# Token tiles of 128 rows with a remainder shared by four images, and a down product laid out by tokens, in a fused image-and-text transformer layer

## Chip, cores and metric

The kernel runs on one core of a Trainium2 chip, in one launch. The metric is the device time of the launch in microseconds (us), which is to go down. TensorE multiplies matrices, VectorE (DVE), ScalarE (ACT) and GpSimd (POOL) work on elements, SyncE (SP) issues the transfers. In the profile PE is TensorE's matmul row and PEld its loads of the stationary operand.

## The reference

The input is 64 images of 3 x 224 x 224 pixels and for each image 77 text tokens of 256 values. All is fp32.

```
h    = patches(x) @ W_embed + b_embed + pos_embed     # 196 patches of 16x16x3 per image
h    = concat(h, txt)                                 # 273 tokens x 256
n    = layernorm(h)
q, k, v = n Wq^T, n Wk^T, n Wv^T                      # one head of 256
y    = softmax(q k^T) v + n
h    = h + y / norm(y)
n2   = layernorm(h)
h    = h + (silu(n2 wg^T) * (n2 wu^T)) wd^T           # hidden 768, weights int32 / 127
```

## The kernel before

**Numbers.** Products on TensorE take fp32r operands. A value is split into a high part, rounded by ACT, and a low part, which DVE or POOL gets by subtraction. A product is three matmuls (high x high, low x high, high x low: `mm3`, lines 501 to 503). The int weights of the feed-forward have no low part, so its products are two matmuls (`mm_int`, 620 and 621). A transpose is a matmul with the identity as moving operand, into one of two PSUM banks `tp` ("transposing"), which ACT and DVE then empty.

**Tiles.** The 273 tokens of an image are three tiles of 98, 98 and 77 rows (T = 3). With tokens in the free dimension a matmul has 274 columns. Per image these are on TensorE: the projection by Wq^T Wk (`project`, 12 matmuls), the scores (`scores`, 18), the probabilities times x (`weigh`, over three tiles of keys, 18), that times Wv (`attend`, 18 of 256 columns), gate and up (24 each, six chunks c of 128 hidden values), down (`down`, 24; the output has the channels in the partitions). Transposes: x and z (`transpose_tokens`, 555), probabilities (595), the embedding (547), the output of down back to token rows (`transpose_down`, 672), and pixels (`fill`, 524). The patches of two images are embedded together (`embed`, 36 matmuls of 392 columns a pair).

**Order.** The kernel is a software pipeline written out by hand for each engine, with counting semaphores between them. A slot handles the attention of image n, the feed-forward of image m = n - 1, the start of image n + 1 (embedding, statistics, x_norm, `transpose_x`, `project`) and the end of image n - 2 (`transpose_down` and `finish`). Odd and even slots have different orders; two slots are one round of the loop (a pair of images). Each engine runs its own list strictly in order. On PE a slot is: scores 0, `transpose_z`, further scores, gate 0, up 0, then transposes of probabilities between gates and ups, weigh, gate 3, up 3, attend, `transpose_x`, the last gates and ups, project for n + 1, down for m. PE goes on to `scores` when both halves of the projection are split (`proj_split`), to `transpose_z` when z is done (`normed`), and in `down` takes chunk c when POOL has split it (`hid_split`).

**The chain behind attention.** DVE forms y from attend (1178), ACT its squares with a row sum (932), POOL the inverse norm (`inverse_norm`, 414), DVE h_mid (`add_normed`, 1186), its statistics (1193, 1199), POOL 1/std (380, 383), DVE z_norm (`normalise_z`, 1206), and PE transposes it in the next slot. POOL takes in the same queue the low parts of hid (`hid_lo`, 419) and of x (`x_lo`, 409), and x_norm (403). SP loads pixels and text and stores the results.

Of the kernel before, what the change touches and what calls it, by code (L numbers as in the profile page):

```python
# [12 lines left out]
P = 128  # L35
# [4 lines left out]
def fusion_layer(nc, x, txt, w_embed, b_embed, pos_embed, wq, wk, wv, w_gate, w_up, w_down, out):  # L40
# [9 lines left out]
    half_rows = patches // 2  # L50
    ROWS = (half_rows, half_rows, text)
    TOKEN0 = (0, half_rows, patches)
    T = len(ROWS)
    DC = dim // P
    HC = hidden // P
    TEXT_LOADED = 16
    STORES = 2 * 16
# [20 lines left out]
    ODD_USES = ("z0", "z1", "probs0", "probs1", "probs2", "h", "out0",  # L78
              "out1", "fill0", "x0", "x1", "fill1", "fill2")
    EVEN_USES = ("z0", "z1", "out0", "h", "probs0", "probs1", "probs2",  # L80
              "fill3", "out1", "fill4", "fill5", "x0", "x1")
# [4 lines left out]
    USES = {ODD: left(ODD_USES), EVEN: left(EVEN_USES), FIRST: left(EVEN_USES, "out", "z"),  # L86
            SECOND: left(ODD_USES, "out"),
# [3 lines left out]

# [12 lines left out]

# [11 lines left out]

    SPLITS = {kind: left(names, "out", "h") for kind, names in USES.items()}
# [3 lines left out]
    class Slot:  # L121

        def __init__(self, kind, k):
            self.kind, self.k = kind, k
# [3 lines left out]
            self.outs = kind not in (FIRST, SECOND)  # L128
# [11 lines left out]
        def his(self, name):  # L140

            return self.k * HI_BODY + HI_START[self.kind] + SPLITS[self.kind].index(name) + 1

    with ExitStack() as ctx:
# [7 lines left out]

            return sb(name + "_hi", shape, F32R), sb(name + "_lo", shape, F32R)

# [10 lines left out]
        pos = sb("pos_bias", [half_rows, 2, dim])  # L165
        bias = sb("bias_rows", [half_rows, dim])
        ident = sb("identity", [P, P])
        eps = sb("eps", [P, T])
        neg_half = sb("minus_half", [P, T])
        h = [sb(f"h{i}", [half_rows, T, dim]) for i in range(2)]  # L170
        xn = [sb(f"x_norm{i}", [half_rows, T, dim]) for i in range(2)]
        xT = split("x_T", [P, DC, wide])
        tT = split("xw_T", [P, DC, tokens])
        xs = split("x_split", [half_rows, T, dim])
        uT = split("probs_x_T", [P, DC, tokens])
        embT = sb("embedding_T", [P, DC, PAIR, patches])
        downT = sb("down_T", [P, DC, tokens])
        probs = sb("probs", [half_rows, T, tokens])
        pT = split("probs_T", [half_rows, T, wide])
        y = sb("y", [half_rows, T, dim])  # L180
        ysq = sb("y_squared", [half_rows, T, dim])
        h2_both = sb("h_mid", [P, 2, T, dim])
        h2 = [h2_both[0:half_rows, i] for i in range(2)]
        z = sb("z_norm", [half_rows, T, dim])
        zT = split("z_T", [P, DC, wide])
        th = [sb(f"tanh{i}", [P, tokens]) for i in range(2)]
        ga = [sb(f"gated{i}", [P, tokens]) for i in range(2)]
        hid = [sb(f"hid{i}", [P, tokens]) for i in range(HIDS)]
        hidT = split("hid_T", [P, HC, wide])
        res_both = sb("result", [P, 2, T, dim])  # L190
        res = [res_both[0:half_rows, i] for i in range(2)]

        assert 2 * T * dim == DC * hidden
        wstage = [h2_both[:].rearrange("p a t d -> p (a t d)"), sb("w_stage", [P, DC * hidden])]
        wint = res_both[:].rearrange("p a t d -> p (a t d)").bitcast(I32)
        stats = [sb(f"bn{i}", [half_rows, T, 6]) for i in range(2)]
        mv = [sb(f"mean_var{i}", [half_rows, T, 2]) for i in range(2)]
        var_eps = [sb(f"var_eps{i}", [half_rows, T]) for i in range(2)]
        rstd = [sb(f"rstd{i}", [half_rows, T]) for i in range(2)]
        nmax = sb("minus_max", [half_rows, T])  # L200
        den = sb("denominator", [half_rows, T])
        rden = sb("one_over_denominator", [half_rows, T])
        neg_mean = sb("minus_mean", [half_rows, T])
        shift = sb("minus_mean_rstd", [half_rows, T])
        neg_one = sb("minus_one", [P, T])
        ssq = sb("y_square_sum", [half_rows, T])
        lo_max = sb("w_lo_max", [P, T])
        lo_any = sb("w_lo_any", [P, 2])
        lo_flag = sb("w_lo_flag", [1, 1], I32)
        rnorm = sb("one_over_norm", [half_rows, T])  # L210
# [7 lines left out]

# [12 lines left out]
        stored = [sem(f"stored{i}") for i in range(2)]  # L231
        transposed = sem("transposed")
        tp_hi = sem("transposed_hi")
        tp_split = sem("transposed_split")
        embedded = sem("embedded")
        emb_out = sem("emb_out")
        bn_done = [sem(f"bn_done{i}") for i in range(2)]
        mv_done = [sem(f"mv_done{i}") for i in range(2)]
        eps_done = [sem(f"eps_done{i}") for i in range(2)]
        rstd_done = [sem(f"rstd_done{i}") for i in range(2)]  # L240
        normed = [sem(f"normed{i}") for i in range(2)]
        projected = sem("projected")
# [1237 lines left out]
```

## Time and profile before

| | |
|---|---|
| time, median of 3 runs | 1731.65 us (1728.97 to 1732.3) |
| span of the profiled execution | 1730.1 us, the only figure given for its own time |
| PE busy | 1644.1 us, 95% |
| PEld busy | 1600.7 us, 93% |
| DVE busy | 1397.9 us, 81% |
| ACT busy | 1036.3 us, 60% |
| POOL busy | 731.8 us, 42% |
| transfers | 66.05 MB, 38 GB/s |

The span runs from the first to the last instruction. The busy time of PE is a union of records that overlap, since a matmul starts before the one ahead has left the array. So the duration of one matmul says little of its cost: the distance from one start to the next does. One round of the loop, two images, takes about 51.3 us.

### The profile page before, as it was taken

Reading aid. Unit: us, or ns where it says so; the run is one execution under the profiler, and the core shown is the slowest. Engines: PE = TensorE matmul, PEld = TensorE weight load, DVE = VectorE, ACT = ScalarE, POOL = GpSimd, SP = SyncE. Lnnn points to the kernel's source line nnn. Section 1 sums busy time; section 2 is a strip of 40 time slices with the busy share of each in tenths; the row PEclk is TensorE's granted clock in tenths of the full one; section 3 lists DMA queues with packets and bytes.
Section 4 is the critical chain, followed back from the end, with each engine's and each line's share of the span. In section 5 each row is a group of like instructions: output and inputs, shape, how many; then the busy total and the mean of one; then the engine's idle time right before and its main releaser. Section 6 shows DMA issues by size and latency. Waiting matters only on the chain.

```text
span 1730.1 us, 42090 instructions
## 1 busy us (share of the span) xinstructions
PE 1644.1 (95%) x12912; PEld 1600.7 (93%) x12912; DVE 1397.9 (81%) x3478; ACT 1036.3 (60%) x2957; POOL 731.8 (42%) x1238
## 2 busy tenths in 40 slices
PE   5689999999999999999999999999999999999997
PEld 4589999999999999999999999999999999999986
DVE  3568889888888888888988888888888888888885
ACT  3356666666566665666665666666666666566653
POOL 0225345434444444444543534543444444444452
PEclk9789999999999999999999999999999999999999
DMA  5101111101111101111110111110111110111000
GB/s 157 31 4 46 43 38 44 43 10 44 43 38 44 44 21 32 44 39 42 44 34 18 44 43 38 44 43 11 44 43 38 44 44 21 31 44 41 12 16 21
DMA packets 31628, 66.05 MB, mean 38 GB/s; under 512 B 2892, under 2 KB 28658, under 8 KB 28914
## 3 DMA queue, kind: packets, MB, share of 16 engines
q1 hardware_dynamic: 31602, 65.72, 14.4%
q8 instruction: 15, 0.25, 0.1%
q14 instruction: 11, 0.09, 0.0%
HBM read 47.81 MB, written 17.89 MB: 38 GB/s over the span
## 4 chain that ended last, share of the span: by engine, by line
PE 73%; DVE 18%; issue 6%; ACT 2%; DMA 1%; POOL 0%; DVEq 0%; POOLq 0%; SPq 0%; ACTq 0%
PE feed_forward L620 14%; PE feed_forward L621 13%; PE attention L501 11%; PE attention L502 11%; PE attention L503 11%; DVE h_mid L1186 8%; PE transposing L555 4%; DVE z_norm L1206 3%; PE transposing L672 3%; PE transposing L595 3%; PE transposing L524 3%; PE transposing L547 2%; ACT tanh L951 2%; DVE hid L1229 1%; DVE patches_T_lo L1141 1%
## 5 line engine op out<-in xcount | busy, mean ns | idle before, releaser
L419 POOL TENSOR_TENSOR hid_T_lo<-hid,hid_T_hi 128x273 fp32r<-128x273 f32 x384 | 277.1, 734 | 272.2 <-ACT hid_T_hi L889 272.1
L1229 DVE TENSOR_TENSOR hid<-gated,feed_forward 128x273 f32<-128x273 f32 x384 | 166.2, 433 | 96.3 <-PE feed_forward L621 80.1
L620 PE MATMUL feed_forward<-z_T_hi,w_up_T_hi 128*128 128x274 f32 x768 | 228.6, 315 | 1.3 <-DVE gated L1220 1.3
L620 PE MATMUL feed_forward<-z_T_hi,w_gate_T_hi 128*128 128x274 f32 x768 | 220.4, 305 | 0.0
L389 POOL TENSOR_TENSOR minus_mean<-mean_var,minus_one 98x3 f32<-98x3 f32 x64 | 12.3, 192 | 475.9 <-DVE mean_var L1199 475.9
L621 PE MATMUL feed_forward<-z_T_lo,w_up_T_hi 128*128 128x274 f32 x768 | 210.4, 291 | 0.0
L621 PE MATMUL feed_forward<-z_T_lo,w_gate_T_hi 128*128 128x274 f32 x768 | 210.0, 290 | 0.0
L620 PE MATMUL feed_forward<-hid_T_hi,w_down_T_hi 128*128 128x274 f32 x768 | 203.6, 297 | 2.7 <-POOL hid_T_lo L419 2.7
L889 ACT ACTIVATE hid_T_hi<-hid 128x273 fp32r<-128x273 f32 x384 | 164.5, 428 | 65.3 <-DVE hid L1229 62.3
L621 PE MATMUL feed_forward<-hid_T_lo,w_down_T_hi 128*128 128x274 f32 x768 | 199.5, 290 | 0.0
L951 ACT ACTIVATE tanh<-feed_forward 128x273 f32<-128x273 f32 x384 | 151.8, 395 | 73.3 <-PE feed_forward L621 68.5
L1220 DVE SCALAR_TENSOR_TENSOR gated<-tanh,feed_forward 128x273 f32<-128x273 f32 x384 | 167.3, 436 | 29.4 <-ACT tanh L951 20.7
L1186 DVE SCALAR_TENSOR_TENSOR h_mid<-y,one_over_norm,h 98x256 f32<-98x256 f32 (+1 forms) x192 | 159.4, 843 | 10.4 <-POOL one_over_norm L414 10.3
L409 POOL TENSOR_TENSOR x_split_lo<-x_norm,x_split_hi 98x256 fp32r<-98x256 f32 (+1 forms) x192 | 148.1, 792 | 8.3 <-ACT x_split_hi L889 8.3
L620 PEld LDWEIGHTS feed_forward<-hid_T_hi,w_down_T_hi 128*128 128x128 f32 x768 | 145.4, 189 | 4.6 <-POOL hid_T_lo L419 4.0
L620 PEld LDWEIGHTS feed_forward<-z_T_hi,w_up_T_hi 128*128 128x128 f32 x768 | 146.1, 190 | 2.1 <-DVE gated L1220 1.9
L621 PEld LDWEIGHTS feed_forward<-z_T_lo,w_up_T_hi 128*128 128x128 f32 x768 | 146.7, 191 | 0.0
L621 PEld LDWEIGHTS feed_forward<-z_T_lo,w_gate_T_hi 128*128 128x128 f32 x768 | 146.4, 191 | 0.0
L620 PEld LDWEIGHTS feed_forward<-z_T_hi,w_gate_T_hi 128*128 128x128 f32 x768 | 145.9, 190 | 0.0
L621 PEld LDWEIGHTS feed_forward<-hid_T_lo,w_down_T_hi 128*128 128x128 f32 x768 | 145.2, 189 | 0.0
L501 PE MATMUL attention<-patches_T_hi,w_embed_hi 128*128 128x392 f32 x384 | 137.2, 357 | 1.2 <-DVE patches_T_lo L1141 1.2
L1206 DVE TENSOR_SCALAR z_norm<-h_mid,mean_var,rstd 98x256 f32<-98x256 f32 (+1 forms) x192 | 130.8, 734 | 5.8 <-POOL rstd L383 2.0
(123 smaller groups left out, 5260.7 us busy)
## 6 DMA issues: line engine op xcount, KB each, us to landing
raw_pixels<-in_x SPq DMA_DIRECT2D x32, 1176.0 KB
out_h<-result SPq DMA_DIRECT2D x64, 196.0 KB
h<-in_txt SPq DMA_DIRECT2D x64, 77.0 KB
out_h<-result SPq DMA_DIRECT2D x64, 77.0 KB
w_stage<-in_L_tok_W_embed SPq DMA_DIRECT2D x1, 768.0 KB, 10.1
result<-in_L_ffn_w_gate SPq DMA_DIRECT2D x1, 768.0 KB, 9.2
result<-in_L_ffn_w_up SPq DMA_DIRECT2D x1, 768.0 KB, 4.8
result<-in_L_ffn_w_down SPq DMA_DIRECT2D x1, 768.0 KB, 4.7
```

Source lines behind the costliest of these rows:

```text
L419: nc.gpsimd.tensor_tensor(hidT[1][:, c, 0:tokens], hid[HID(m_par, c)][:, :], hidT[0][:, c, 0:tokens].bitcast(F32), ALU.subtract).then_inc( ...
L501: nc.tensor.matmul(dst, left[0], right[0], start=start, stop=False)
L502: nc.tensor.matmul(dst, left[1], right[0], start=False, stop=False)
L503: return nc.tensor.matmul(dst, left[0], right[1], start=False, stop=stop)
L620: nc.tensor.matmul(dst, weights[0], right[0], start=start, stop=False)
L621: return nc.tensor.matmul(dst, weights[0], right[1], start=False, stop=stop)
L889: nc.scalar.activation(dst, src, ACT.Copy).then_inc(signal, 1)
L951: nc.scalar.activation(th[c % 2][:, :], fb[(2 * c) % 3][:, 0:tokens], ACT.Tanh, scale=0.5 * INT_SCALE).then_inc(tanh_done, 1)
L1186: nc.vector.scalar_tensor_tensor(h2[par][0:r, t, :], y[0:r, t, :], rnorm[0:r, t:t + 1], h[par][0:r, t, :], ALU.mult, ALU.add).then_inc(h2_ ...
L1206: nc.vector.tensor_scalar(z[0:r, t, :], h2[par][0:r, t, :], mv[1][0:r, t, 0:1], rstd[1][0:r, t:t + 1], ALU.subtract, ALU.mult).then_inc(no ...
L1220: nc.vector.scalar_tensor_tensor(ga[c % 2][:, :], th[c % 2][:, :], 1.0, fb[(2 * c) % 3][:, 0:tokens], ALU.add, ALU.mult).then_inc(gated, 1)
L1229: nc.vector.tensor_tensor(hid[HID(m_par, c)][:, :], ga[c % 2][:, :], fb[(2 * c + 1) % 3][:, 0:tokens], ALU.mult).then_inc(hid_done, 1)
```

## The change

Tokens are tiled as two tiles of 128 rows (MAIN = 256) and a remainder of REM = 17 text tokens. The remainders of four images (QUAD = 4) are stacked to 68 rows (RROWS) and go together where rows are tokens. `each_slot` replaces the four loops; its body has four slots, and a slot knows its place j in the quad.

- **Scores** keep three groups of 6 matmuls; the third has 17 queries and zero columns up to 128.
- **Weigh**: the keys of the remainder are stacked three times (high, high, low probabilities at partitions 0, 32, 64 against high, low, high x), so that one matmul of 96 rows stands for three: 14 matmuls. POOL copies the 17 columns of probabilities two more times (`copy_rem_probs`), and SP stacks x by three transfers per image (`stack_x_rem`).
- **Attend**: two tiles, 12 matmuls per image. POOL gathers the remainder's columns (`gather_u_rem`), and `attend_rem` does 6 more for all four, in the slot of the fourth image. SP moves the 17 reciprocals of each image to their rows (`move_rden`).
- **Transposes**: x and probabilities get two of 128 rows and a `pick`, a matmul with 17 or 18 columns of the identity that is a product in full fp32 and not a transpose. z gets two, and one more of 68 rows in one slot of four.
- **Gate, up, tanh, gated, hid and their splits** have 256 columns in three slots of four and 324 in the fourth (the slot behind a full quad).
- **Down** is by tokens: hid is the stationary operand, w_down the moving one with 256 columns; 24 matmuls, and 12 more once in four images. `transpose_down`, ACT's copy out of PSUM and the two uses of `tp` a slot are gone; `finish` reads PSUM at the end of the same slot.
- **Squares, x split, y, h_mid, z and statistics** have two tiles, and one more of 68 rows once in four images, in the slot of the fourth image. z_norm stays on DVE.

```diff
-    half_rows = patches // 2
-    ROWS = (half_rows, half_rows, text)
-    T = len(ROWS)
+    T = 2
+    MAIN = T * P
+    REM = tokens - MAIN
+    QUAD = 4
+    RROWS = QUAD * REM
+    K_REM = COPIES * REM_PAD
+    FF_WIDE = MAIN + RROWS
...
+            def pick(dst, src, rows, first, count):
+                return nc.tensor.matmul(dst, src, ident[0:rows, first:first + count],
+                                        start=True, stop=True)
...
             def transpose_probs(n, key, use, bank):
...
+                rows, at = (P, key * P) if key < T else (K_REM, MAIN)
+                for t in range(T):
...
+                    turn(tp[bank][0:rows, t * P:(t + 1) * P], probs[:, t, at:at + rows], P)
...
+                pick(tp[bank][0:rows, MAIN:wide], probs[:, T, at:at + rows], P, 0, wide - MAIN
+                     ).then_inc(transposed, 1)
...
-                for j in range(T):
-                    done = mm3(ab[f][:, 0:wide], [q[0:ROWS[j], j, f * P:(f + 1) * P] for q in xs],
-                               [q[0:ROWS[j], j, :] for q in pT], j == 0, j == T - 1)
+                for t in range(T):
+                    mm3(ab[f][:, 0:wide], [q[:, t, f * P:(f + 1) * P] for q in xs], [q[:, t, :] for q in pT],
+                        t == 0, False)
+                nc.tensor.matmul(ab[f][:, 0:wide], x_rem[:, j, f * P:(f + 1) * P], p_rem[:, :], start=False, stop=True
+                                 ).then_inc(weighted, 1)
...
+            def attend_rem(n):
+                pe.wait_ge(u_rem_set, n + 1)
+                for f in range(DC):
+                    done = mm3(A_REM[0:RROWS, 0:dim], [u_rem[:, part, f, :] for part in range(2)],
+                               [w[:, f, :] for w in wvT], f == 0, f == DC - 1)
+                done.then_inc(attended_rem, 1)
...
+            def down_tile(dst, at, rows, m, general):
+                for c in range(HC):
+                    if at == 0:
+                        pe.wait_ge(hid_split, HC * m + c + 1)
+                    hi, lo = [q[:, c, at:at + rows] for q in hidT]
+                    nc.tensor.matmul(dst, hi, wdT[0][:, c, :], start=c == 0, stop=False)
...
+                    done = nc.tensor.matmul(dst, lo, wdT[0][:, c, :], start=False, stop=c == HC - 1)
```

The odd slot after it, on PE (the fourth image of a quad has `last_j`), and its POOL list:

```
PE:   gates(4); transpose_x f0, f1; ups(4); if last_j: attend_rem(n); gates(5); ups(5); fills(1)
      project 0 (last_j: waits y_rem_done), project 1; fills(2); down
POOL: copy_rem_probs; low(0); statistics and x_norm of n + 1; low(1); low(2); gather_u_rem
      inverse_norm(n, last_j) (last_j: waits squared_rem); low(3); low(4); low(5)
      inverse_std(1, n, last_j); x_lo of n + 1
```

ACT takes `squares_rem` ahead of tanh 5. DVE takes y of the remainder ahead of gated 5, its h_mid behind hid 5, and its statistics with the others.

## Rows read from the trace of the kernel before

**Rows 1.** The page: span, busy time by engine, chain by engine
```profile
span 1730.1 us, 42090 instructions
...
PE 1644.1 (95%) x12912; PEld 1600.7 (93%) x12912; DVE 1397.9 (81%) x3478; ACT 1036.3 (60%) x2957; POOL 731.8 (42%) x1238
...
PE 73%; DVE 18%; issue 6%; ACT 2%; DMA 1%; POOL 0%; DVEq 0%; POOLq 0%; SPq 0%; ACTq 0%
```

**Rows 2.** Windows, one round: stretch, us, PE, PEld, DVE, ACT, POOL busy, clock, DMA
```profile
1371.34:1422.66 51.32, 50.37 (x404) 49.27 (x403) 43.23 (x109) 32.01 (x92) 22.83 (x39) 1.00 0.14 38
```

**Rows 3.** Timeline of PE (start, us): down's first and last of 24, attend's second and eighteenth
```profile
1375.33 0.29 PE L620 MATMUL feed_forward<-hid_T_hi,w_down_T_hi 128*128 128x274 f32 x1
...
1378.29 0.29 PE L621 MATMUL feed_forward<-hid_T_lo,w_down_T_hi 128*128 128x274 f32 x1
...
1417.19 0.28 PE L502 MATMUL attention<-wv_T_hi,probs_x_T_lo 128*98 128x256 f32 x1
...
1419.08 0.28 PE L503 MATMUL attention<-wv_T_lo,probs_x_T_hi 128*77 128x256 f32 x1
```

**Rows 4.** Timeline of PE: groups of transposes and what follows each; four fp32 products
```profile
1391.52 0.82 PE L672 MATMUL transposing<-identity,down_T 128*98 128x128 f32 x6
1392.09 0.37 PE L620 MATMUL feed_forward<-z_T_hi,w_up_T_hi 128*128 128x274 f32 x1
1392.30 0.29 PE L621 MATMUL feed_forward<-z_T_lo,w_up_T_hi 128*128 128x274 f32 x1
...
1411.16 0.40 PE L595 MATMUL transposing<-identity,probs 98*77 98x98 f32 x3
1411.36 0.37 PE L620 MATMUL feed_forward<-z_T_hi,w_up_T_hi 128*128 128x274 f32 x1
...
1411.96 0.53 PE L524 MATMUL transposing<-identity,patch_pixels 84*128 84x84 f32 x5
1412.28 0.37 PE L620 MATMUL feed_forward<-z_T_hi,w_gate_T_hi 128*128 128x274 f32 x1
...
27.84 1.89 PE L689 MATMUL transposing<-h_mid 128*128 128x256 f32 x8
```

**Rows 5.** Timeline of PE: the three places of a round where it sits idle
```profile
1373.03 0.34 PE L503 MATMUL attention<-patches_T_lo,w_embed_hi 128*128 128x392 f32 x1
1373.72 0.39 PE L501 MATMUL attention<-x_T_hi,w_qk_hi 128*128 128x274 f32 x1 [0.35 <-DVE x_T_lo L1141]
...
1399.91 0.37 PE L620 MATMUL feed_forward<-hid_T_hi,w_down_T_hi 128*128 128x274 f32 x1
...
1403.36 0.37 PE L501 MATMUL attention<-x_T_hi,xw_T_hi 128*98 128x274 f32 x1
...
1404.83 0.29 PE L503 MATMUL attention<-x_T_lo,xw_T_hi 128*98 128x274 f32 x1
1405.64 0.30 PE L555 MATMUL transposing<-identity,z_norm 98*128 98x98 f32 x1 [0.53 <-DVE z_norm L1206]
```

**Rows 6.** Timeline of the odd slot: DVE, ACT, POOL and SP behind weigh and attend
```profile
1391.64 0.44 DVE L1141 TENSOR_TENSOR probs_x_T_lo<-attention,probs_x_T_hi 128x273 fp32r<-128x273 f32 x1
...
1398.23 1.27 DVE L1186 SCALAR_TENSOR_TENSOR h_mid<-y,one_over_norm,h 98x256 f32<-98x256 f32 x1
...
1403.21 2.29 DVE L1206 TENSOR_SCALAR z_norm<-h_mid,mean_var,rstd 98x256 f32<-98x256 f32 x3
...
1390.37 0.94 ACT L910 ACTIVATE patch_pixels<-raw_pixels 84x896 f32<-84x896 f32 x1
...
1391.21 0.40 ACT L889 ACTIVATE probs_x_T_hi<-attention 128x273 fp32r<-128x273 f32 x1
...
1397.01 0.85 POOL L414 TENSOR_TENSOR one_over_norm<-y_square_sum,minus_half 98x3 f32<-98x3 f32 x1 [1.54 <-ACT y_squared L932]
1397.82 1.41 POOL L419 TENSOR_TENSOR hid_T_lo<-hid,hid_T_hi 128x273 fp32r<-128x273 f32 x2
...
1400.83 0.32 SPq L343 DMA_DIRECT2D h<-in_txt  x1
```

More of the change, by code:

```diff
@@ L115, in fusion_layer @@
     USE_START, PER_BODY = offsets(BEFORE, USES)
-    SPLITS = {kind: left(names, "out", "h") for kind, names in USES.items()}
+    SPLITS = {kind: left(names, "h") for kind, names in USES.items()}
     HI_START, HI_BODY = offsets(BEFORE - 1, SPLITS)
@@ L184, in fusion_layer @@
[L184 to L194, printed above, removed]
@@ L348, in _, with stack_x_rem @@
[L348 to L356 removed]
+            def stack_x_rem(s):
+                if s.j == 0:
+                    after(x_rem_split, s.quad + 1)
+                for copy, part in enumerate((0, 1, 0)):
+                    sp.dma_start(x_rem[REM_PAD * copy:REM_PAD * (copy + 1), s.j, :].bitcast(F32),
+                                 xs_rem[part][REM * s.j:REM * s.j + REM_PAD, :].bitcast(F32)
+                                 ).then_inc(x_rem_loaded[s.j], 16)
@@ new lines, in slot @@
+            def slot(s):
+                if s.kind in (SECOND, ODD):
+                    after(px_moved, MOVES * (s.k + 1))
+                    sp.dma_start(raw[:, :], x_rows[bass.ds((s.k + 1) * px_rows, px_rows), :]
+                                 ).then_inc(px_loaded, 16)
+                stack_x_rem(s)
+                if s.ahead:
+                    if above_zero(T * s.n):
+                        after(h2_done, T * s.n)
+                    load_text(s.n + 1, s.m_par)
+                if s.j == 0:
+                    copy_rem(s)
+                if s.j == 1 and s.kind != ODD_LAST:
+                    after(rem_copied, 32 * (s.quad + 1))
+                    load_rem(s.quad + 1)
+                if s.ff and s.kind != SECOND:
+                    store(s.n - 2, s.par)
+                    if s.j == 1:
+                        store_rem(s.quad - 1)
+                move_rden(s)
@@ L759, in odd_slot @@
+                ups(2)
+                for f in range(DC):
+                    weigh(n, s.j, s.quad, f, s.use("probs2") + 1)
+                gates(3)
+                ups(3)
                 attend(n, 0)
-                if at.refill:
-                    fill(0, k + 1, at.use("fill0"), at.bank("fill0"))
+                fills(0)
                 attend(n, 1)
-                if at.ff:
-                    gate(m, 4, general)
-                if at.ahead:
-                    pe.wait_ge(emb_out, DC * (k + 1))
@@ L831, in even_slot @@
+                for f in range(DC):
+                    weigh(n, s.j, s.quad, f, s.use("probs2") + 1)
+                fills(4)
+                ups(3)
+                gates(4)
+                fills(5)
                 for t in range(T):
                     attend(n, t)
-                if at.ff:
-                    up(m, 4, general)
-                if at.ahead:
-                    transpose_x(n + 1, 1, 0, at.use("x0"), at.bank("x0"))
-                if at.ff:
-                    gate(m, 5, general)
-                    up(m, 5, general)
@@ L863, in pipeline, with slot @@
+                if s.ff:
+                    down(m, s.m_last, general)
+            def pipeline(general):
+                def slot(s):
+                    if s.kind != FIRST:
+                        (odd_slot if s.odd else even_slot)(s, general)
+                each_slot(pe, slot)
+                end = Slot(END, pairs, QUAD - 1, quads - 1).end
                 for f in range(DC):
-                    transpose_z(images - 1, f, end + f, (end + f) % 2)
-                for i in range(2):
-                    transpose_down(images - 2, i, end + 2 + i, (end + i) % 2)
+                    transpose_z(images - 1, True, quads - 1, f, end + f, (end + f) % 2)
@@ L867, in pipeline @@
                 pe.wait_ge(tp_split, end + 2)
                 for c in range(HC):
-                    gate(images - 1, c, general)
-                    up(images - 1, c, general)
-                for f in range(DC):
-                    down(images - 1, f, general)
-                for i in range(2):
-                    transpose_down(images - 1, i, end + 4 + i, (end + i) % 2)
-            even_slot(0, FIRST, False)
+                    gate(images - 1, c, FF_WIDE, general)
+                    up(images - 1, c, FF_WIDE, None, general)
@@ L877, in _ @@
+                down(images - 1, True, general)
+            even_slot(Slot(FIRST, 0, 0, 0), False)
             pe.wait_ge(w_lo_seen, 6)
@@ L1041, in odd_slot @@
-                if at.ahead:
-                    x_part(n + 1, 0, 0)
+                tanhs(4)
+                if s.ahead:
+                    for f in range(DC):
+                        tokens_hi(xT[0], f, tokens, s.use(f"x{f}"), s.bank(f"x{f}"))
+                if s.last_j:
+                    squares_rem(s.quad)
+                tanhs(5)
+                high(4)
+                high(5)
+                if s.ahead:
+                    x_part(n + 1, s.m_par, 0)
                     projection_hi(n + 1, 0)
```

1455 lines of the change are left out of this document (771 added, 684 removed).

## The prediction, made before the changed kernel had run

> **What bounds the kernel now.** I read the page first. PE is busy for 1644.1 of 1730.1 us and DVE for 1397.9; the chain that ended last is 73% PE and 18% DVE [rows 1]. So the kernel is bound by PE's work, with some waits for DVE's chain. Then a window of one round: 51.32 us for two images, PE 50.37, DVE 43.23, ACT 32.01, POOL 22.83, granted clock 1.00, that is 2.4 GHz [rows 2]. Nearly everything repeats at this period, so I count in fours of images (a quad, two rounds, 102.6 us before, 16 of them).
>
> The price of a matmul is the distance between starts. Down's 24 of 274 columns go from 1375.33 to 1378.29: 2.96 / 23 = 0.128 us. Attend's 256 columns go from 1417.19 to 1419.08 in 16 steps: 0.118 [rows 3]. Six transposes with 128 moving columns take 0.57 (0.095 each), three of 98 take 0.20, five of 84 take 0.32 (0.064 each, with 128 stationary columns), and the first matmul behind a group holds the next up by 0.21 where 0.128 is usual: a switch costs 0.08 [rows 4].
>
> PE is idle in three places of a round. Before project, on x_T_lo: 0.69 between starts where 0.18 is usual, 0.5. In down, which waits for the low parts from POOL: 1399.91 to 1403.36 is 3.45 against 24 x 0.128 + 0.08, 0.3. Before `transpose_z`: 0.81 against 0.13, 0.7 [rows 5]. That is 1.5 a round and 3.0 a quad.
>
> **PE's work, per quad.** Both sides are counted from the code.
> - Weigh: 18 to 14 matmuls an image, 16 fewer: -16 x 0.128 = -2.0.
> - Attend: 72 to 48 + 6 = 54: -18 x 0.118 = -2.1.
> - Gate and up: 192 of 274 columns become 144 of 256 and 48 of 324. At 324 I scale 0.128 to 0.151. 144 x -0.010 + 48 x 0.023 = -0.3.
> - Down: 96 x 0.128 = 12.3 becomes 108 x 0.118 = 12.7: +0.4. (The stationary operand is now 128 columns of hid; before it was 128 of w_down.)
> - Transposes, groups with their switches. `transpose_down` goes: 0.57 + 0.08 in the odd slot, and I take the same in the even one: 4 x 0.65 = -2.6. z: two of 128 (0.19) instead of three (0.20) per half, and a third once: 0. x: per half 0.19 and a pick (0.13, below) instead of 0.20: 8 x 0.12 = +1.0. Probabilities: the same, three groups an image: 12 x 0.12 = +1.4. Together -0.2.
> - Scores and project keep their matmuls. The stationary operand of scores gets wider (98 to 128 columns); the 128-wide one of down has the same 0.128 [rows 3], so nothing.
>
> Sum -4.2 a quad. The unknown in it is **the pick**: a product in full fp32 with 17 or 18 columns, 5 an image, 20 a quad, which the trace doesn't show. The nearest is the product of Wq and Wk at the start: 4 products are 8 records, 1.89 us in all, at most 0.24 a record of 256 columns [rows 4]. So a pick is two records. At few columns I price a record at the 84-column transpose, 0.064, so 0.13 a pick. Below: two at nothing but a quarter of that, 0.03. Above: two records of the long kind, 0.48, or more likely two switches on top, 0.29. I take 0.13, since its few columns put it nearest to the short transpose.
>
> The Trainium skill, "TensorE: Matmul & The Clock Gate", section "LDWEIGHTS (loading the stationary operand)", puts a load at P / 1.2 ns, 107 ns for 128 columns. The trace disagrees here: 84-column transposes with 128 stationary columns follow each other at 64 ns [rows 4]. By that rule 40 pick records and some 56 transposes of 128 columns would cost 2.4 more a quad than by the trace. "FP8 and Floating Point Precision", section "TensorE Precision Notes", gives true fp32 four passes; the row has two records a product. Were a pick four records of the short kind, 2.6 more.
>
> **Other engines.** DVE loses a quarter of y, h_mid, z and of the statistics, about 2 us an image of 21.6; ACT loses the copy of down and a quarter of squares and x split. PE stands over both: DVE is at 43.2 of 51.3 [rows 2], so this is worth nothing but in the chain below. POOL gains two small copies a slot; 273 columns cost it 0.70 [rows 6], so 102 and 68 elements are at most that each, and its 22.8 of 51.3 hide them. The copy of the probabilities is awaited only by the third group of transposes, the gather only by `attend_rem`. `finish` moves to DVE's end of the slot and may delay maxima by 0.7; but `finish` used to stand in front of the embedding's sum, so it is a shift. SP issues take 0.32 each [rows 6]. In the slot behind a quad, SP waits for the low part of x's remainder, issues three stacks, and only then the text load; `move_rden` holds it in each slot until the reciprocals. Text is needed by the statistics, behind the third group of transposes (1411.16), and is asked for at 1400.83 now; I expect about 1408.5 in that slot. Nothing, or at worst 1 us a quad.
>
> **The waits, per quad.** The stall on x_T_lo (2 x 0.5) stays, as the same POOL work stands in DVE's way. In the odd slot of the second image, y, squares, h_mid, statistics and z have two tiles, and the inverse norm comes about 1 us earlier; the 0.3 and 0.7 go. A residue of 0.2 there I leave in the range. New in odd slots: weigh ends 0.5 earlier and gate 3 and up 3 are followed directly by attend, since `transpose_down` is gone. But ACT's high part of weigh's second half starts at 1391.21, right behind a pixel move of 0.94, and its low part is at 1391.64 [rows 6]. ACT can't be much earlier; attend, 1.0 after weigh now, has to wait some 0.4: 2 x 0.4. In even slots gate 0 may wait 0.15; left to the range too.
>
> **The fourth image** costs most. `attend_rem` ends about 3.3 us behind attend 1; then y of the remainder, `squares_rem` (tanh 5 is queued behind it on ACT), and only then the inverse norm. I put it at 1.1 later than now, relative to PE. Behind it in POOL's queue are low 3, low 4 and low 5, and DVE's h_mid has to wait while POOL works: 1398.23 to 1399.50 for one op, as the low parts run 1397.82 to 1399.23 [rows 6]. So low 5 comes about 2.8 after down starts, where down wants it after 1.2: 1.7. DVE has `projection_lo` behind the three statistics, so the scores of the next image wait 1.3 more. Then three z with POOL's x_lo beside them (2.29 now [rows 6]): 0.4 more. 3.4 in all.
>
> Waits after: 1.0 + 0.8 + 3.4 = 5.2 against 3.0, +2.2.
>
> **Sum.** -4.2 + 2.2 = -2.0 a quad, x 16 = -32 us. Startup gets some more transfers ahead of w_gate, and the last feed-forward 324 columns and no copy and transposes behind it; I take +-1 as nothing. The profiled span of 1730.1 becomes 1698. The median of the three runs is 1.6 above the span, so I forecast **1700 us**.
>
> **Rivals.**
> 1. *The waits don't grow.* DVE and ACT have less to do, and the delays of one slot eat the slack of the next. With the waits at 3.0, -4.2 x 16 = -67: 1664. For it: DVE's load falls by a tenth. Against: the order of the queues in the fourth slot, which no speed changes.
> 2. *Slower, by the picks.* Place: PE, five an image, between transposes and products. If each record pays a switch of 0.08, a pick is 0.29: +3.2 a quad, +1.2 net, 1751; with 0.48 a pick, 1811. It decides from 0.23 a pick on (0.13 + 2.0 / 20). For it: switches between kinds do cost 0.08 in the trace. Against: it is seen once behind a group, not at each record.
> 3. *No change.* The waits of the fourth slot are 5.4, not 3.4, since late scores push the chain of image n + 1 as well: 1732.
> 4. *The two rules on TensorE.* A pick record held at 0.107 by the load of its operand, or a pick of four records. Against either: the 0.064 and the two records a product [rows 4]. They would give 1738 and 1741.
>
> That the change doesn't do what it says is out: the counts are fixed in the code.
>
> **Chances.** Forecast 0.62 (its own range 1680 to 1716), rival 1 0.19, rival 3 0.07, rival 2 0.10, rival 4 0.02. Faster takes the first two and a part of the third, 0.83; about 0.2% (3.5 us) is what a measurement can tell from no change: same 0.05, slower 0.12. The range goes from 1657, somewhat below rival 1, to 1731, where the third case begins.
>
> **What would show it.** PE's instructions per two rounds fall by weigh 16, attend 18; starts at 0.118 in gate and down; pick records at 0.06 apart, with the next group undelayed. In the odd slots PE idle before attend on the low part of weigh. In each second odd slot idle inside down on POOL, before scores, and before the z transposes, 3 us together; in the others none. The x_T_lo wait stays. I am wrong if the fourth slot shows no such idle, if a pick takes over 0.23, or if the rounds are of equal length.

## The result, and the profile after

The changed kernel takes 1726.3 us (median of 7 runs, 1724.96 to 1728.27), against 1731.65 in the same comparison: ratio 0.9971, 95% interval 0.9960 to 0.9982. It is 5.3 us faster. I had forecast 32 us, 1700, and a range up to 1731 that holds 1726 only at its upper end. The sign was right and the size was not, so the question is where some 27 us went.

The page after, in the lines that answer to [rows 1], with the two queues that carry instructions:

```profile
span 1726.5 us, 40846 instructions
...
PE 1604.3 (93%) x12400; PEld 1561.0 (90%) x12400; DVE 1226.2 (71%) x3158; ACT 952.3 (55%) x2685; POOL 701.7 (41%) x1269
...
q14 instruction: 82, 0.67, 0.1%
q8 instruction: 21, 0.34, 0.1%
...
PE 67%; DVE 13%; issue 12%; POOL 5%; ACT 1%; DVEq 1%; DMA 1%; POOLq 0%; SPq 0%; ACTq 0%
```

PE's busy time fell by 39.8 us and the span by 3.6. In the chain, PE fell from 73% to 67% and "issue", where an engine waits for nothing that the profile shows, rose from 6% to 12%. One line has a new size: q14, which moves instructions, has 82 packets where the kernel before had 11.

The windows of one quad in quarters (the fourth image's slot begins at 1372.30) answer to [rows 2]; the columns are the same:

```profile
1300.10:1325.70 25.60, 25.26 (x195) 24.95 (x196) 19.64 (x50) 14.34 (x40) 11.05 (x19) 1.00 0.31 78
1325.70:1351.30 25.60, 25.06 (x204) 24.70 (x203) 18.67 (x50) 15.26 (x43) 10.16 (x19) 1.00 0.06 20
1351.30:1377.00 25.70, 24.00 (x195) 23.59 (x195) 18.42 (x50) 14.72 (x44) 10.20 (x19) 1.00 0.29 74
1377.00:1402.60 25.60, 23.79 (x184) 22.62 (x184) 18.63 (x50) 14.51 (x41) 12.26 (x21) 1.00 0.00 0
```

From the same point of one quad to the next it is 102.59 us (1270.16 to 1372.75), against 102.66 before. So PE has less to do and the quad is as long as it was; the 4 us of the spans lie in the start and the tail. PE's missing time is in the last two windows. The third one's loss is a single wait that I had not foreseen. The timeline of DVE around the end of the third image's slot:

```profile
1370.79 0.40 DVE L1283 TENSOR_SCALAR z_norm<-h_mid,mean_var,rstd 128x256 f32<-128x256 f32 x1
1372.58 0.69 DVE L1349 SCALAR_TENSOR_TENSOR result<-feed_forward,h_mid 128x512 f32<-128x512 f32 x1 [1.39 <-PE feed_forward L781]
1375.71 0.44 DVE L1237 TENSOR_REDUCE minus_max<-attention 128x1 f32<-128x273 f32 x1 [2.44 <-PE attention L609]
```

and of PE beside it:

```profile
1372.92 0.29 PE L609 MATMUL attention<-x_T_lo,xw_T_hi 128*128 128x274 f32 x1
1373.05 0.60 PE L612 MATMUL transposing<-identity,z_norm 128*128 128x128 f32 x4
...
1374.89 0.29 PE L609 MATMUL attention<-x_T_lo,xw_T_hi 128*128 128x274 f32 x1
1376.87 0.38 PE L746 MATMUL feed_forward<-z_T_hi,w_gate_T_hi 128*128 128x256 f32 x1 [1.70 <-DVE z_T_lo L1216]
```

The idle time of 2.44 before maxima is put down to PE's scores, but the last matmul of those scores began at 1372.92 and the engine's own queue was free from 1373.27. PE had long been done. What lies between `finish` (L1349) and maxima (L1237) on DVE is the end of the loop: the jump back to its head at L137. The sequencer of DVE (DVEq) takes the branches, and the rows of the loop's line show it from there. Here, and then in the kernel before:

```profile
L137 DVEq COMPARE_BRANCH  x1: 63/63/63, 1372.7 to 1372.7; - x1
L137 DVEq FUSED_REGOPS  x1: 104/104/104, 1375.5 to 1375.5; - x1
```

```profile
L1439 DVEq COMPARE_BRANCH  x1: 56/56/56, 1325.2 to 1325.2; - x1
L1439 DVEq FUSED_REGOPS  x1: 85/85/85, 1325.6 to 1325.6; - x1
```

From the branch to the sequencer's next instruction it is 2.8 us (2.8 to 3.1 at the 13 jumps back that 14 rounds take), where the kernel before had 0.3 at each of its 28. PE runs on until gate 0 and there waits 1.85 us (1.98 between starts where 0.13 is usual) for the low part of z. It does so 13 times, once for each jump.

The other places, in the fourth slot. Attend waits for weigh's low part, and the x transposes for patches_T_lo:

```profile
1387.64 0.28 PE L747 MATMUL feed_forward<-z_T_lo,w_up_T_hi 128*128 128x256 f32 x1
1388.22 0.38 PE L607 MATMUL attention<-wv_T_hi,probs_x_T 128*128 128x256 f32 x1 [0.30 <-DVE probs_x_T L1216]
...
1390.84 0.29 PE L615 MATMUL transposing<-identity,x_norm_rem_next 68*128 68x17 f32 x2
1391.39 0.44 PE L612 MATMUL transposing<-identity,x_norm 128*128 128x128 f32 x2 [0.25 <-DVE patches_T_lo L1216]
...
1397.35 0.28 PE L781 MATMUL feed_forward<-w_down_T_hi,hid_T_lo 128*128 128x256 f32 x1
1398.20 0.39 PE L778 MATMUL feed_forward<-w_down_T_hi,hid_T_hi 128*128 128x256 f32 x1 [0.57 <-POOL hid_T_lo L529]
...
1401.62 0.29 PE L609 MATMUL attention<-x_T_lo,xw_T_hi 128*128 128x274 f32 x1
1402.65 0.44 PE L612 MATMUL transposing<-identity,z_norm 128*128 128x128 f32 x2 [0.74 <-DVE z_norm_rem L1287]
```

Between starts these are 0.58 (0.12 is usual), 0.55 (0.14), 0.85 (0.12) and 1.03 (0.12). Down begins at 1396.20 and its products come 0.12 apart, as in gate; the scores that follow down don't wait.

### The profile page after: what moved, and what is told of

It is laid out like the page before. It is cut to its first block, busy times and chain, and to the rows that moved or that the text cites. A ratio compares the mean times of both kernels' runs of the same rounds, so it can differ in the third digit from the quotient of the medians.

```text
span 1726.5 us, 40846 instructions
## 1 busy us (share of the span) xinstructions
PE 1604.3 (93%) x12400; PEld 1561.0 (90%) x12400; DVE 1226.2 (71%) x3158; ACT 952.3 (55%) x2685; POOL 701.7 (41%) x1269
## 4 chain that ended last, share of the span: by engine, by line
PE 67%; DVE 13%; issue 12%; POOL 5%; ACT 1%; DVEq 1%; DMA 1%; POOLq 0%; SPq 0%; ACTq 0%
PE attention L607 10%; PE feed_forward L746 9%; PE attention L608 9%; PE attention L609 9%; PE feed_forward L747 8%; PE transposing L612 6%; PE feed_forward L778 5%; PE feed_forward L781 5%; PE transposing L635 3%; PE transposing L615 2%; DVE bn L1292 1%; DVE patches_T_lo L1216 1%; DVE feed_forward_parts L1342 1%; POOL hid_T_lo L529 1%; DVE z_T_lo L1216 1%
## 5 line engine op out<-in xcount | busy, mean ns | idle before, releaser
L529 POOL TENSOR_TENSOR hid_T_lo<-feed_forward_parts,hid_T_hi 128x256 fp32r<-128x256 f32 (+1 forms) x384 | 304.8, 802 | 119.2 <-ACT hid_T_hi L980 118.2
L746 PE MATMUL feed_forward<-z_T_hi,w_gate_T_hi 128*128 128x256 f32 (+1 forms) x768 | 221.2, 306 | 23.6 <-DVE z_T_lo L1216 23.6
L1334 DVE SCALAR_TENSOR_TENSOR feed_forward_parts<-feed_forward_parts,feed_forward 128x256 f32<-128x256 f32 (+1 forms) x384 | 167.8, 437 | 101.4 <-ACT feed_forward_parts L1050 94.7
L1342 DVE TENSOR_TENSOR feed_forward_parts<-feed_forward_parts,feed_forward 128x256 f32<-128x256 f32 (+1 forms) x384 | 165.2, 430 | 102.4 <-PE feed_forward L747 90.7
L746 PE MATMUL feed_forward<-z_T_hi,w_up_T_hi 128*128 128x256 f32 (+1 forms) x768 | 227.1, 314 | 1.3 <-DVE feed_forward_parts L1334 1.3
L778 PE MATMUL feed_forward<-w_down_T_hi,hid_T_hi 128*128 128x256 f32 (+1 forms) x864 | 214.5, 288 | 12.3 <-POOL hid_T_lo L529 12.3
L980 ACT ACTIVATE hid_T_hi<-feed_forward_parts 128x256 fp32r<-128x256 f32 (+1 forms) x384 | 164.2, 427 | 85.7 <-DVE feed_forward_parts L1342 85.7
L781 PE MATMUL feed_forward<-w_down_T_hi,hid_T_lo 128*128 128x256 f32 (+1 forms) x864 | 209.7, 282 | 0.0
L747 PE MATMUL feed_forward<-z_T_lo,w_gate_T_hi 128*128 128x256 f32 (+1 forms) x768 | 208.6, 290 | 0.0
L747 PE MATMUL feed_forward<-z_T_lo,w_up_T_hi 128*128 128x256 f32 (+1 forms) x768 | 208.1, 289 | 0.0
L478 POOL TENSOR_TENSOR minus_mean<-mean_var,minus_one 128x3 f32<-128x3 f32 (+1 forms) x64 | 12.5, 195 | 366.1 <-DVE mean_var L1302 247.3
```

The source lines that it names most:

```text
L529: nc.gpsimd.tensor_tensor(hidT[1][:, c, 0:ff_cols], hid[HID(m_par, c)][:, 0:ff_cols], hidT[0][:, c, 0:ff_cols].bitcast(F32), ALU.subtract) ...
L746: nc.tensor.matmul(dst, weights[0], right[0], start=start, stop=False)
L747: return nc.tensor.matmul(dst, weights[0], right[1], start=False, stop=stop)
L778: nc.tensor.matmul(dst, hi, wdT[0][:, c, :], start=c == 0, stop=False)
L781: done = nc.tensor.matmul(dst, lo, wdT[0][:, c, :], start=False, stop=c == HC - 1)
L980: nc.scalar.activation(dst, src, ACT.Copy).then_inc(signal, 1)
```

## The experiments

**1 and 2. The jump of DVE.** Theory A: DVE's loop holds four slots now and two before; its head is no longer at hand at the jump and is fetched anew. Rivals: DVE waits for another engine there, or the fetching as such costs. In the first, only DVE's loop is written out:

```
-            each_slot(dve, slot)
+            unrolled_slots(slot)      (the same slots, for i in range(quads - 2))
```

> The changed kernel with VectorE's loop written out in full (the other engines keep theirs). Theory A (the 1.84 us that gate 0 waits in every fourth slot is VectorE's jump back to the head of its loop, whose body now holds four slots, not two: VectorE stands still for 2.4 us after finish, although the scores have been there for longer, and instruction packets move just then): the stop goes in all 14 rounds of the loop, PE gets back up to 1.84 us each, so about 1726 - 14 x 1.84 = 1700 us, and VectorE's idle time ahead of the maxima of the fourth slot falls under 1 us. Rival B (VectorE waits there for something else, a PSUM bank or a semaphore of another engine): no change, 1726. Rival C (it is the fetching as such, not the jump: a written-out program has to fetch all of its instructions): the stops move to other places, 1726 or more.

Measured: 1697.63 us (1695.23 to 1700.07), ratio to the kernel before 0.9806 (0.9788 to 0.9823). That is 28.7 less than the changed kernel, 2.2 for each of the 13 jumps; a quad inside the loop takes 100.4 to 100.5 us where it took 102.5 to 102.8. At the same place DVE goes on at once:

```profile
1348.78 0.69 DVE L1364 SCALAR_TENSOR_TENSOR result<-feed_forward,h_mid 128x512 f32<-128x512 f32 x1 [1.39 <-PE feed_forward L796]
1349.47 0.44 DVE L1252 TENSOR_REDUCE minus_max<-attention 128x1 f32<-128x273 f32 x1
```

The second keeps the loop and moves its ends (shown against the loop of `each_slot`):

```
+            slot(Slot(ODD, 2, 3, 0), 0)
             with dve.Fori(0, quads - 2) as i:
-                slot(Slot(ODD, 2 * i + 2, 3, i))
+                slot(Slot(ODD, 2 * i + 2, 3, i), 1)
...
+                slot(Slot(ODD, 2 * i + 4, 3, i + 1), 0)
```

(part 0 is a slot up to its reciprocals, part 1 the rest.)

> The changed kernel with only the place of VectorE's jump moved: its loop now begins behind the reciprocals of the fourth slot, where it is idle for 2.71 us in every odd slot while PE embeds, ahead of up 1. The instructions between the jumps and their order are the same. Theory A: the stop of 2.4 us falls on the idle 2.71 us, PE no longer waits in gate 0, about 1700 us. Rival B (the stop is not the jump's): it stays ahead of the fourth slot's maxima, 1726. Rival D (the jump costs more than the idle time there holds): between 1700 and 1726, with a new wait of PE at gate 1 or up 1 of the fourth slot.

Measured: 1701.97 us (1700.07 to 1702.2), ratio 0.9830 (0.9814 to 0.9847), 24.3 less than the changed kernel, with the same 82 packets on q14:

```profile
1358.96 0.17 DVE L1252 RECIPROCAL one_over_denominator<-denominator 128x3 f32<-128x3 f32 x1
1361.85 0.42 DVE L1342 TENSOR_TENSOR feed_forward_parts<-feed_forward_parts,feed_forward 128x256 f32<-128x256 f32 x1 [2.73 <-PE feed_forward L747]
```

```profile
L1556 DVEq COMPARE_BRANCH  x1: 63/63/63, 1358.7 to 1358.7; - x1
L1556 DVEq FUSED_REGOPS  x1: 104/104/104, 1361.5 to 1361.5; - x1
```

The jump now falls on idle time that DVE has in each odd slot anyway while PE embeds (2.71 in the changed kernel). Same instructions, same jumps, same packets, and the branch still takes its 2.8 us: only where it stands changed, and most of the time came back. That rules out the rival that fetching as such costs. Of the 4.3 us between the two versions some 3 lie in the loop's quads (100.6 to 100.9 each against 100.4 to 100.5), where PE waits a little longer before attend (10.1 us in all on probs_x_T, against 8.3); the rest is open.

**3 and 9. The two controls on the kernel before.** Double the length of DVE's loop there, and nothing else:

```
-            with dve.Fori(2, pairs - 1) as k:
-                odd_slot(k, ODD)
-                even_slot(k, EVEN)
+            with dve.Fori(0, (pairs - 3) // 2) as i:
+                for j in range(2):
+                    odd_slot(2 * i + 2 + j, ODD)
+                    even_slot(2 * i + 2 + j, EVEN)
+            odd_slot(pairs - 2, ODD)
+            even_slot(pairs - 2, EVEN)
```

> The kernel before with nothing changed but the length of VectorE's loop: 14 rounds of four slots, not 29 of two. Theory A (a body of four slots is not held, one of two is): about 70 more instruction packets on the queue that moved 11, an idle stretch of some 2.5 us of VectorE at each jump that was not there, and up to 14 x 1.9 = 27 us more, 1745 to 1760 (less if the kernel before has more slack at that place). Rival (the length of the body does not matter): 1731, with the packets as before.

Measured: 1736.06 us (1734.79 to 1738.89), ratio 1.0033 (1.0019 to 1.0047). The packets came, the price did not: 5.2 us, not 14 to 27.

```profile
q14 instruction: 79, 0.65, 0.1%
```

```profile
1379.79 1.87 DVE L1206 TENSOR_SCALAR z_norm<-h_mid,mean_var,rstd 98x256 f32<-98x256 f32 x3
1383.01 0.44 DVE L1161 TENSOR_REDUCE minus_max<-attention 98x1 f32<-98x273 f32 x1 [1.35 <-PE attention L503]
```

The length of the body brings the packets and the stop, but what the stop costs is set by the instructions ahead of the jump. The sequencer's rows show it:

```profile
L1439 DVEq COMPARE_BRANCH  x1: 63/63/63, 1379.9 to 1379.9; - x1
L1439 DVEq FUSED_REGOPS  x1: 104/104/104, 1382.8 to 1382.8; - x1
```

The stop is 2.9 us, as long as in the changed kernel. It begins 0.1 us behind the start of the first of three z, which take 1.87 us in all and run beside it. In the changed kernel it begins 0.1 us behind the start of `finish`, which stands at the slot's end, takes 0.69, and itself waits 1.39 for down. So DVE's idle time before maxima is 1.2 to 1.6 us here, where the kernel before has 0.9 anyhow: some 0.35 more at each of 13 jumps, 4.6 of the 5.2. In the changed kernel it is 2.4 to 2.7 where the written-out loop has none.

The other control writes DVE's loop out in the kernel before.

> The kernel before, with nothing but VectorE's loop written out: the control of the first experiment. Theory (the written-out loop helps only by the stop at the jump, and the kernel before has no such stop): 1731, within 0.2%. Rival (writing it out is itself worth something, by register instructions that go): up to 28 us less, and then the stop is not the cause of the missing gain.

Measured: 1731.34 us against 1731.44, ratio 1.0002 (0.9992 to 1.0012). Writing out is worth nothing where there is no stop.

**10. Eight slots a round.** The changed kernel with `dve.Fori(0, (quads - 2) // 2)` around two quads.

> The changed kernel (1726.3), with VectorE's loop in 7 rounds of eight slots, not 14 of four: half as many jumps, the same instructions. Theory (a price for each jump, none for what is fetched in line): half of the 28.7 us that the written-out loop gave comes back, 1712, and VectorE's stop of 2.4 us stands at every second fourth slot only. Rival (a price by the amount fetched): 1726 as before.

Measured: 1723.95 us (1722.37 to 1724.48), ratio 0.9956 (0.9939 to 0.9973). Half was expected, 1712, and it is 2.4. The stop does stand at every second fourth slot only, but it is longer: 3.26 us of DVE, not 2.44.

```profile
1370.17 0.69 DVE L1349 SCALAR_TENSOR_TENSOR result<-feed_forward,h_mid 128x512 f32<-128x512 f32 x1 [1.76 <-PE feed_forward L781]
1374.12 0.44 DVE L1237 TENSOR_REDUCE minus_max<-attention 128x1 f32<-128x273 f32 x1 [3.26 <-issue]
```

The sequencer's rows agree: from the branch to the next instruction it is 3.4 to 3.6 us, not 2.8. PE's wait at gate 0 in the loop is 16.0 us in 6 stops, 2.67 each, where it was 22.5 in 13, 1.73 each. So 6.5 less are waited there, and only 2.4 show in the time. What took the rest is TensorE's clock (stretch, us, PE, PEld, DVE, ACT, POOL busy, clock, DMA):

```profile
1169.30:1172.60 3.30, 2.82 (x13) 2.82 (x14) 1.96 (x6) 1.70 (x7) 0.28 (x1) 0.50 0.00 0
1173.00:1177.00 4.00, 4.00 (x28) 3.94 (x28) 1.30 (x4) 1.52 (x5) 0.73 (x1) 1.00 0.00 0
```

At four of its six stops, near the end of PE's 2.6 us of idle time, the granted clock fell to its lower level, 1.2 GHz, for 3.4 to 6.8 us, and the starts in gate are 0.21 apart there. At the 13 shorter stops of the changed kernel it stayed at 2.4 GHz. The quads tell the price: 100.5 to 100.6 us without a stop, 103.4 and 103.6 with a stop alone, 104.7 to 106.2 with a stop and the lower clock. So a stop costs 2.9 where it cost 2.1, and the clock 6.8 in all: 6 x 2.9 + 6.8 = 24 against 13 x 2.1 = 27. Neither "a price per jump" nor "a price per amount" holds as I put them: why the stop itself gets longer with a longer body stays open.

**4 and 11. The pick, doubled.** Each pick of the probabilities twice, then only the third of each slot (`if key == T`):

```
+                pick(tp[bank][0:rows, MAIN:wide], probs[:, T, at:at + rows], P, 0, wide - MAIN)
                 pick(tp[bank][0:rows, MAIN:wide], probs[:, T, at:at + rows], P, 0, wide - MAIN
                      ).then_inc(transposed, 1)
```

> The changed kernel with each pick of the probabilities (the fp32 product against columns of the identity) issued twice; the second writes the same values. It measures the pick, the largest unknown of the forecast: 3 a slot, 12 a quad. By the records (0.14 us each) 16 x 12 x 0.14 = 27 us more, 1753. By the forecast's price 0.13: 25 more. By the bounds 0.03 and 0.48: 6 and 92 more. PE is the bound there, so nearly all of it should show.

Measured: 1818.30 us (1815.26 to 1819.67), ratio 1.0501 (1.0484 to 1.0519): 92 us more, not 27. Read alone it would say 0.48 a pick. The records say otherwise: one line of the page and two of PE's waits (us in total, times, longest).

```profile
q8 instruction: 139, 2.28, 0.6%
```

```profile
PE transposing L612 <- issue: 31.7, 14, 2.6
PE attention L607 <- issue: 29.5, 14, 6.2
```

PE itself now stands still, 13 times in the loop at each of two places (the view counts one more of each outside of it), and q8, which had 21 packets, has 139. The first place is PE's own jump, where its sequencer now takes 3.4 to 3.9 us and took 0.27; the second is some 3 us behind it, at no jump. So PE's own loop had outgrown what it holds. Run 11 asks how near the edge the changed kernel is.

> The changed kernel (1726.3) with only one of the three picks of the probabilities in a slot issued twice, 64 more in all. Doubling all 192 cost 92 us; leaving them out gave 40 back, 0.21 each. Theory (all doubled, PE's loop outgrew what is held: PE itself stood still for 3.9 us a round, and its instruction packets rose from 21 to 139; a third as many still fit): 64 x 0.13 to 0.21 = 9 to 13 us more, 1735 to 1740, with 21 packets. If they don't fit either: 1735 to 1740 and some 55 us on top. If there is no such edge and a second pick costs 0.48: 31 us more, 1757.

Measured: 1746.06 us (1744.69 to 1749.51), ratio 1.0093 (1.0074 to 1.0113): 19.8 more, and four picks a round were enough.

```profile
q8 instruction: 138, 2.26, 0.6%
```

```profile
1385.62 0.28 PE L783 MATMUL feed_forward<-w_down_T_hi,hid_T_lo 128*128 128x256 f32 x1
1387.76 0.39 PE L607 MATMUL attention<-x_T_hi,xw_T_hi 128*128 128x274 f32 x1 [1.86 <-issue]
```

```profile
L137 PEldq COMPARE_BRANCH  x1: 3717/3717/3717, 1383.7 to 1383.7; - x1
```

I had not counted that PE's stop, 2.0 us at its own jump, covers DVE's at the same place: gate 0's wait on z_T_lo is gone there. DVE's stop costs PE 1.9 on the mean of 13, PE's own 2.0. So 13 x (2.0 - 1.9) + 64 x 0.21 = 15 of the 19.8. In run 4, with a second stop of 2.6, 13 x (4.6 - 1.9) + 192 x 0.21 = 75 of the 92. The clock is the likely rest. It fell to the lower level at 4 of PE's 13 stops here, and these quads took 104.9 to 105.0 us where the others took 103.1 to 103.6: about 6. In run 4 it fell in 12 of 13 quads, which took 109.1 to 110.0. The one without took 106.8, of which some 0.9 is a shorter second stop, so I estimate 12 x 1.4 = 17 us or somewhat more. The sums are good to about 3 us.

**8. The pick, left out.** On top of the version with DVE written out. The columns of the shared rows' probabilities are not computed:

```
-                    turn(tp[bank][0:rows, t * P:(t + 1) * P], probs[:, t, at:at + rows], P)
...
-                pick(tp[bank][0:rows, MAIN:wide], probs[:, T, at:at + rows], P, 0, wide - MAIN
-                     ).then_inc(transposed, 1)
+                    done = turn(tp[bank][0:rows, t * P:(t + 1) * P], probs[:, t, at:at + rows], P)
+                done.then_inc(transposed, 1)
```

> On top of the version with VectorE's loop written out (1697.6 us). The picks of the probabilities are left out, so the columns of the shared rows' probabilities are not computed; all else runs. It measures the pick from below, with no engine's code longer than before. By the records (0.14 us of PE each, 3 a slot, 64 slots): 27 us less, 1671. If doubling them cost 92 us because a pick costs 0.48: 1606. If the doubling cost 25 us of PE's work and the rest by PE's own loop having grown past what is held: 1671 again.

Measured: 1657.83 us (1657.73 to 1658.94), ratio 0.9578 (0.9562 to 0.9594): 39.8 less, 0.21 a pick. The timeline of PE in the changed kernel, and then here:

```profile
1354.38 0.38 PE L612 MATMUL transposing<-identity,probs 128*128 128x128 f32 x2
1354.59 0.29 PE L615 MATMUL transposing<-identity,probs 128*128 128x18 f32 x2
1354.74 0.36 PE L746 MATMUL feed_forward<-z_T_hi,w_up_T_hi 128*128 128x256 f32 x1
```

```profile
1297.76 0.38 PE L627 MATMUL transposing<-identity,probs 128*128 128x128 f32 x2
1297.90 0.36 PE L758 MATMUL feed_forward<-z_T_hi,w_gate_T_hi 128*128 128x256 f32 x1
```

The group takes 0.36 with the pick and 0.14 without. The pick's own two records take 0.15 of that; the transposes ahead of it are held up by the rest. A price read from an instruction's own records missed a third of what it costs.

**5 to 7. The waits that are left**, on top of the version with DVE written out (1697.63). In odd slots:

```
+                fills(0)                      (PE: ahead of attend 0)
                 attend(n, 0)
-                fills(0)
...
-                    move_pixels(k + 1, 1)     (ACT: no longer between weigh's high parts)
                 weighed_hi(n, 1)
...
                     fill_hi(0, s.use("fill0"), s.bank("fill0"))
+                    move_pixels(k + 1, 1)
```

and on DVE `fills(0)` ahead of `ups(3)`.

> On top of the version with VectorE's loop written out (1697.6 us). In odd slots the first fill of the next patches stands ahead of attend on PE, ScalarE's second pixel move stands behind the high part of that fill (where ScalarE idles 1.34 us) and not between the two high parts of weigh, and VectorE takes the fill's low part ahead of up 3. Theory: attend's wait on the low part of weigh (0.7 a slot) and the wait of the x transposes on patches_T_lo (0.45 a slot) both go, 2.3 us a quad, 15 quads: 35 us less, 1663. Rival: down and z of the fourth slot are late by their own chains and PE then waits the same time there; only the other odd slot gains: 18 us less, 1680. Rival: the pixel move is late for the fills behind it, no gain or a loss.

Measured: 1690.44 us (1690.21 to 1691.78), ratio 0.9767 (0.9750 to 0.9783): 7.2 less, not 35. Both waits are gone from PE's list (8.3 on probs_x_T, 8.0 on patches_T_lo, as it counts them), but down's wait on hid_T_lo went from 12.5 to 15.5, and PE's products wait 4.1 on feed_forward_parts where it was 1.3. That is the first rival's mechanism, with a gain still below its 18; how much is the second rival, a late pixel move, no run separates. I had added the two waits as if nothing stood behind them.

In the fourth slot, PE's `attend_rem` right behind attend 1, POOL's gather ahead of the x norm of the remaining rows, `squares_rem` directly behind tanh 4, and on DVE:

```
+                if s.last_j:
+                    add_attended_rem(s.quad, n)
                 gates(4)
...
+                    add_normed(n, s.par, 0)
+                    add_normed(n, s.par, 1)
                     gates(5)
```

> On top of the version with VectorE's loop written out (1697.6 us). In the fourth image's slot the work of the four images' remaining rows starts earlier: the gather ahead of their x norm on POOL, attend of the remaining rows directly behind attend on PE, y and the square sum right behind the others, and VectorE's h_mid of the two tiles ahead of gate 5. The chain from attend to z of the remaining rows (9.2 us now, the last thing PE waits for in that slot) starts 1.5 to 2 us earlier. Theory (the fourth slot's waits in down and before the z transposes, 1.3 and 1.7 us, are the serial chain of the shared rows): 1.5 to 2.5 us a quad less, 22 to 37 us less, 1661 to 1675. Rival (they are the mere amount of work on POOL and VectorE): under 0.5 a quad, 1690 or more.

Measured: 1677.22 us (1675.62 to 1678.59), ratio 0.9690 (0.9674 to 0.9706): 20.4 less, 1.4 a quad, just under the theory's 22. The wait on z_norm_rem fell from 10.6 to 5.0 and down's on hid_T_lo from 12.5 to 7.9. So these waits come mostly from where the shared rows' chain stands in the queues; the edit also moves h_mid of the two tiles, and no run tells its part apart.

> Both of these edits. If the waits are separate, the gains add: 1627 to 1645. If what one frees is waited for in the other's place, it is little better than the better of the two.

Measured: 1671.15 us (1670.24 to 1673.43), ratio 0.9656 (0.9639 to 0.9672): 26.5 less, where the two apart gave 27.6. They add, though the sum stays short of the 1627 to 1645 that I expected, since each had given less. This version beats the kernel before by 59.7 us and the changed one by 55.

## Why the prediction was right in its sign and wrong in its size

Per quad, forecast and found (waits between starts in the quad from 1300 to 1403, both odd slots where there are two):

| term | forecast | found |
|---|---|---|
| PE's work | -4.2 | -3.8 (99.7 to 95.9) |
| wait on x_T_lo | 1.0 | 0 |
| attend on weigh's low part | 0.8 | 1.4 |
| fourth slot: down, scores, z, next slot | 1.7, 1.3, 0.4, 0 | 1.0, 0, 1.0, 0.5 |
| x transposes on patches_T_lo | none | 0.9 |
| gate 0 on z_T_lo, at DVE's jump | none | 1.85 |
| all waits | 5.2 | 6.7 |

**The step that failed** is in "Other engines": "`finish` moves to DVE's end of the slot and may delay maxima by 0.7; but `finish` used to stand in front of the embedding's sum, so it is a shift." I priced at nothing what costs 28.7 us. It has two halves: the loop's body went from two slots to four, for which the sum has no term, and `finish` now stands, waiting for down, directly ahead of the jump. Run 3 shows that the first alone costs 5 us, run 9 that without it the jump costs none, run 2 that moving the jump away from there gives most of it back. With that one wait away the kernel takes 1697.63, against the forecast of 1700. The forecast was also lucky there: the other waits missed in both directions and nearly cancelled (5.2 forecast, 4.8 found beside the jump).

The Trainium skill, "Runtime: NRT & Kernel Launch", section "Instruction fetch mechanics", has the rule that I should have weighed: an engine fetches its instructions in blocks of 16 KiB and holds two (PE 128 KiB in all), and a taken branch to something outside of them has to fetch first. The trace agrees for DVE that the jump stops and that code running straight on does not: 2.8 us from the branch to the next instruction, with 5 packets of 8 KB a quad on q14 and none in a window of the same length before, and no stop in the written-out loop.

**PE's work** was right to about 0.4, but not in each part. Starts of 0.118 in gate and down, as forecast. **The pick** is 0.21, not 0.13, still under the 0.23 from which rival 2 would have decided. The group of two transposes and a pick came to 0.36 against 0.32, since a pair of transposes alone is 0.14 and not 0.19. Rival 2 had the right mechanism, a price beyond the records, and too large a size. The 107 ns a load of the Trainium skill, "TensorE: Matmul & The Clock Gate", section "LDWEIGHTS (loading the stationary operand)", would by my estimate give 0.21 for a pick, as found, but 0.21 for the pair that takes 0.14 and 0.43 for the group that takes 0.36; the runs don't bear it out.

**x_T_lo.** The wait went. Before, DVE's second h_mid of the even slot took 1.98 us beside two low parts of POOL, and x_T_lo stood behind it; now the two take 0.77 and 0.70, and x_T_lo begins 1.1 us ahead of project. I had named the work in DVE's way and not looked whether the two still meet.

**Odd slots.** Attend waits behind ACT's pixel move, as forecast, but 0.7 a slot. The x transposes come 0.7 earlier than before against DVE's low part of the fill: what was covered by a third attend, which went, is not now. That wait I had not looked for.

**The fourth slot** waits for the shared rows' chain, 2.5 and not 3.4: down less, the scores not at all, z more. Its size was 0.9 too large, and its split was not right.

## What to carry to other kernels

When a change makes a loop's body longer, look at each engine's jump: the instruction packets per round in the profile, the idle time at the loop's line, and what stands directly ahead of it. Put the jump where the engine idles anyway, or ahead of it work that waits for nothing late, or write out that one engine's loop. Where a few us of a sum stay open, read the granted clock of the stretches around a stop. And a wait that is removed counts only as far as the next queue in line is early: price the pair, not the wait.

## What I had not expected of the hardware

- From DVE's branch to its sequencer's next instruction: 0.3 us with two slots in the body, 2.8 to 3.1 with four (in three kernels), 3.4 to 3.6 with eight; for PE 0.27, and 3.4 to 4.0 once its loop had grown. The profile puts the idle time that comes of it down to the last semaphore, or to "issue".
- A stop of PE can cost twice: at stops of 2.6 to 2.9 us the granted clock fell to 1.2 GHz in 4 of 6 cases, which cost some 1.7 us each; at those of the changed kernel (1.65 to 1.95 us idle) in none of 13, at PE's own in run 11 (1.5 to 2.1) in 4 of 13.
- The changed kernel stands at an edge: four more fp32 picks in PE's round bring its instruction packets from 21 to 138, and a stop of 2.0 us at each of its jumps.
- An fp32 product of 18 columns behind two transposes of 128 costs 0.21 to 0.22 us, with two records of 0.07 each between starts.
